# A graph layer and a routed expert layer: a token's inverse root moved to POOL, a projection's copy moved on ACT, biases as one rounded product

## The chip, the cores and the metric

The kernel runs on one core of a Trainium2 chip. The metric is the device time of one execution in microseconds, of which three runs of the kernel before are shown. The core has five instruction streams: PE (matrix products), DVE (vector work), ACT (functions and copies), POOL (here mostly indirect transfers) and SP (it issues transfers). Each stream is in order; between streams there are semaphores only, and here they are all set by hand.

## The reference

For 8192 tokens `x` of 256 numbers and an adjacency matrix `adj` (8192 x 8192, about two neighbours to a row, at most 64 kept):

```
xn  = layernorm(x)
nb  = mean of xn over the kept neighbours of each row
x1  = x + leaky(xn @ W_line.T + b_line) + (leaky(nb @ W_nb.T + b_nb) where a row has neighbours)
xf  = layernorm(x1)
p   = softmax(xf @ gate.T + adaptive_bias); the 8 best of 64 experts, weights renormed
out = x1 + shared_ffn(xf) + sum over the 8 experts of weight * silu_ffn_e(xf), 512 places per expert
```

The change touches the second layer norm's inverse root (`1/sqrt(var + 1e-5)`), the biases `b_line`, `b_nb` and `adaptive_bias`, and the place of one copy.

## The kernel before, in words

There are three stages. A short one normalizes all tokens and stores them (`xn_d`). The **tile loop** then goes over 64 tiles of 128 tokens, and the **expert loop** over 64 experts. The tile loop is a software pipeline: in step n each engine works on tiles n, n-1, n-2, n-3 and n-4 in a fixed order that the source writes out; `i.back(2)` is the tile two steps back. The first 16 and the last 12 steps are unrolled, between them a hardware loop takes 8 steps a round.

In the program's names, a step does this:

- **DVE** searches the signs of a graph row block for its first eight neighbours (`find`, L852, FIND_INDEX8 over 8200 columns). If a row has more than eight, `find_more` (L874, L881) searches again. Then come the inverse of the count (L858), the maximum of the scores of tile n-3, and `graph_layer_and_route`: L929 makes the leaky projection `lz_sb` of tile n-2 out of `ps_z` and its copy `z_sb`, L933 and L944 add it to `x`, L954 and L964 make mean and variance (`mv`). `second_root` computes `rstd` in twelve small instructions (a start value by an integer shift and three Newton steps, L774 to L785), a few of them put between other instructions by the calls of `between()`, the rest behind `base` (L1017). `row_shift` (L998) ends the step, and the next search follows.
- **ACT** turns the graph's integers into signs (`sign`, L619, 8192 columns), copies `ps_z` to `z_sb` (L631, tile n-2), makes exp and tanh, copies the sums to `sums_t` (L651), scales the identity (L656), clears `near` (L612), scales the row (L665, which waits for the shift), and copies `xf_t`, `h_t` and the ranks.
- **PE** transposes the scaled row (L1173), makes ranks, transposes, scores (L1197 and the gate's bias L1199), the hidden products of the shared network (L1209), the transposed sums over neighbours (L1221, L1227), `ps_y` (L1237) and the projection `ps_z`: first the bias (L1246, a row of ones times a row of biases, in fp32), then the weights (L1249).
- **POOL** gathers the neighbours: eight indirect transfers per tile (L507) once DVE's search is done, and more when flags say so.

What orders the work around the change is each engine's own order and these waits: DVE's L929 waits for `z_copied`; ACT's copy waits for `proj_done`; the row's scaling for `shift_done`; PE's L1173 for `xf_done`, which the row's scaling gives.

In the rows below, names of buffers have lost their numbers, and `near` is the block of gathered neighbours, `bank` a bank of PSUM, `ws_sb` a weight of the shared network.

Of the kernel before, what the change touches and what calls it, by code (L numbers as in the profile page):

```python
# [65 lines left out]
def graph_moe_kernel(nc, x, adj, w_nb_t, b_nb, w_line_t, b_line, gate_t, gate_b,  # L66
# [42 lines left out]
    with ctx:  # L109
# [11 lines left out]
        ones_row = sb("ones_row", [1, P])  # L121
# [8 lines left out]
        gate_b_sb = sb("gate_b_sb", [1, E])  # L130
        bias_sb = sb("bias_sb", [1, 2 * D])
# [47 lines left out]
        root_sb = tsb("root_sb", [P, 2])  # L179
# [70 lines left out]
        weights_in = sem("weights_in")  # L250
        spare_out = sem("spare_out")
# [28 lines left out]
        root_link = sem("root_link")  # L280
        count_link = sem("count_link")
# [67 lines left out]
        N_POOLC = 12  # L349
# [10 lines left out]
        def _(sp):  # L360
# [28 lines left out]
            sp.dma_start(gate_b_sb[:, :], gate_b.rearrange("(a n) -> a n", a=1)).then_inc(weights_in, 16)  # L389
            for part, src in enumerate((b_line, b_nb)):  # L390
                sp.dma_start(bias_sb[:, part * D:(part + 1) * D], src.rearrange("(a n) -> a n", a=1))\
                  .then_inc(weights_in, 16)
# [85 lines left out]
        def _(pool):  # L478
# [3 lines left out]
            pool.memset(ones_row[:, :], 1.0).then_inc(c_pool, 1)  # L482
# [7 lines left out]
            pool.iota(slot_numbers[:, :], pattern=[[1, C]], base=0, channel_multiplier=0,  # L490
                      allow_small_or_imprecise_dtypes=True).then_inc(c_pool, 1)
# [19 lines left out]
            pool.nop().then_inc(more_taken, 1)  # L511

# [12 lines left out]
            def step(i, valid):  # L525
# [71 lines left out]
        def _(act):  # L597
# [9 lines left out]
            act.wait_ge(c_pool, N_POOLC)  # L607

# [14 lines left out]
            def step(i, valid):  # L623
                if valid(-1):
                    sign(i.back(-1))
                if valid(2):
                    t = i.back(2)
                    act.wait_ge(proj_done, t.n + 1)
                    if t.at_least(1):
                        act.wait_ge(z_read, t.n)  # L630
                    act.activation(z_sb[:, :], ps_z[:, :], ACT.Copy).then_inc(z_copied, 1)  # L631
# [26 lines left out]
                if valid(-1):  # L658
                    zero_near(i.back(-1))
                if valid(2):  # L660
# [95 lines left out]
        def _(dve):  # L756
# [74 lines left out]
            dve.wait_ge(c_pool, N_POOLC)  # L831

# [88 lines left out]
            def graph_layer_and_route(tg, tr, between):  # L921
# [47 lines left out]
                between()  # L969
# [7 lines left out]
                between()  # L977

            def second_root(t):


                link = Chain(dve, root_link, ROOT * t.n)

                def one():
                    if link.n == 0:
                        dve.wait_ge(mv_done, t.n + 1)
                        if t.at_least(1):
                            dve.wait_ge(xf_done, t.n)
                    if link.n < ROOT:
                        root(link, mv[:, 1:2], rstd[:, :], (root_sb[:, 0:1], root_sb[:, 1:2]), [link.n])  # L990
                return one

            def row_shift(t):

                dve.wait_ge(root_link, ROOT * (t.n + 1))
# [5 lines left out]
            def gate_hidden(t, between):  # L1001
# [4 lines left out]
                between()  # L1006
# [12 lines left out]
            def step(i, valid):  # L1019
# [10 lines left out]
                between = second_root(i.back(2)) if valid(2) else lambda: None  # L1030
                if valid(2) or valid(3):
                    graph_layer_and_route(i.back(2) if valid(2) else None, i.back(3) if valid(3) else None,
                                          between)
                if valid(3):
                    gate_hidden(i.back(3), between)
                between()
# [338 lines left out]
```

## Time and profile before

| what | us |
|---|---|
| median of 3 runs (range) | 2532.93 (2530.5 to 2534.11) |
| the profiled execution: its own time | 2531.84 |
| its span in the profile | 2529.5 |
| tile loop, first search to last (64 searches) | 61.4 to 1272.6 |
| busy in the whole span: PE, DVE, ACT, POOL | 2184.6, 1890.9, 1504.6, 1270.9 |
| mean granted clock of PE, as a share of 2.4 GHz | 0.922 |

The time of an execution contains the span and 2.3 us around it. Busy time counts an engine's instructions but not its waits; a row of the timeline gives the start from the span's first instruction, the length, the engine, the line, the operation with what it writes and reads, and in brackets how long the engine was idle before and who released it. Instructions of one engine overlap a little, so that the next may start before the one ahead has ended. In the table of stretches the granted clock is 1.00 for 2.4 GHz and 0.50 for 1.2 GHz, and a value between is a mean of the two.

### The profile page before, as it was taken

The page shows a single profiled execution, that of the slowest core. Times are in us where ns is not written, and L with a number is a line of the kernel's source. Part 1 is how long each engine was busy: PE and PEld are TensorE (multiplying, and loading weights), DVE is VectorE, ACT ScalarE, POOL GpSimd, SP SyncE. Part 2 cuts the span into 40 slices and gives each one's busy share as a digit, 9 for nine tenths or more (in the row PEclk, how much of TensorE's full clock was granted, in tenths as well). Part 3 has the DMA queues.
Part 4 walks back from the last instruction along what each step waited for, and adds up shares of the span by engine and source line. Part 5 has one row for each costly group of instructions (what it writes and reads, how often), then busy time and mean ns, then how long its engine had stood idle before and what let it go on. Part 6 is the DMA issues. An engine that isn't in the chain of part 4 may idle for free.

```text
span 2529.5 us, 40353 instructions
## 1 busy us (share of the span) xinstructions
PE 2184.6 (86%) x11969; PEld 1733.3 (69%) x11969; DVE 1890.9 (75%) x4223; ACT 1504.6 (59%) x1987; POOL 1270.9 (50%) x1065
## 2 busy tenths in 40 slices
PE   0399939998399679899986999999999999999997
PEld 0266636665266356666665888888888888888886
DVE  6589969989699869899965766666666666666663
ACT  6577637776377467777733555555555555555553
POOL 0344444444445254454422656675656565656564
PEclk9888968888789778899887999999999999999998
DMA  8967737777367647677605666666666666666663
GB/s 348 403 240 297 288 131 282 286 295 285 135 266 297 235 165 312 260 306 302 267 29 172 154 157 155 157 155 159 151 158 152 158 152 158 154 157 154 158 151 36
DMA packets 211901, 523.24 MB, mean 207 GB/s; under 512 B 53154, under 2 KB 154977, under 8 KB 201430
## 3 DMA queue, kind: packets, MB, share of 16 engines
q1 hardware_dynamic: 134406, 428.08, 44.8%
q0 software_dynamic: 77184, 92.56, 19.6%
q8 instruction: 84, 1.38, 0.2%
q14 instruction: 147, 1.20, 0.1%
q10 hardware_dynamic: 80, 0.02, 0.0%
HBM read 510.74 MB, written 63.06 MB: 227 GB/s over the span
## 4 chain that ended last, share of the span: by engine, by line
PE 62%; ACT 12%; DVE 11%; issue 10%; DMA 3%; POOL 1%; DVEq 1%; POOLq 0%; SPq 0%; ACTq 0%
PE bank L1281 14%; PE bank L1283 14%; PE bank L1282 14%; ACT sign_sb L619 9%; PE bank L1209 4%; PE bank L1227 3%; PE bank L1316 2%; PE bank L1190 2%; PE bank L1249 1%; PE bank L1237 1%; PE bank L1197 1%; DVE lz_sb L929 1%; DVE idx_more L881 1%; DVE sign_sb L874 1%; PE bank L1173 1%
## 5 line engine op out<-in xcount | busy, mean ns | idle before, releaser
L507 POOL DMA_INDIRECT near<-xn_d,idx x512 | 517.4, 1010 | 652.0 <-DVE idx L852 418.6
L852 DVE FIND_INDEX8 idx<-ones,sign_sb 128x8 uint32<-128x8200 bf16 x64 | 556.3, 8693 | 0.3 <-issue 0.3
L619 ACT ACTIVATE sign_sb<-adj_sb,minus_half 128x8192 bf16<-128x8192 int32 x64 | 455.3, 7114 | 103.3 <-DVEq L901 82.5
L567 POOL DMA_INDIRECT gathered<-rows_d,slot_ids x256 | 282.5, 1103 | 413.2 <-DVE slot_ids L1077 324.1
L587 POOL DMA_INDIRECT out<-y_sb,add_ids x256 | 430.1, 1680 | 107.6 <-issue 86.1
L700 ACT ACTIVATE silu<-bank 128x512 f32<-128x512 f32 x256 | 152.0, 594 | 446.4 <-PE bank L1283 446.4
L1281 PE MATMUL bank<-slots_high,w_high 128*128 128x512 f32 x1024 | 406.9, 397 | 5.6 <-issue 3.7
L1283 PE MATMUL bank<-slots_high,w_low 128*128 128x512 f32 x1024 | 400.7, 391 | 0.0
L1282 PE MATMUL bank<-slots_low,w_high 128*128 128x512 f32 x1024 | 400.1, 391 | 0.0
L1096 DVE TENSOR_TENSOR eh_sb<-silu,bank 128x512 f32<-128x512 f32 x256 | 175.3, 685 | 262.7 <-ACT silu L700 262.7
L1227 PE MATMUL bank<-mean_diag,near 128*128 128x128 f32 x2048 | 250.4, 282 | 119.6 <-POOLq L541 112.2
L1227 PEld LDWEIGHTS bank<-mean_diag,near 128*128 128x128 f32 x2048 | 243.8, 199 | 121.2 <-POOLq L541 77.6
L1209 PE MATMUL bank<-ws_sb,xf_t 128*128 128x512 f32 x512 | 308.0, 756 | 0.0
L1090 DVE TENSOR_TENSOR w_low<-w_sb,w_high 128x1024 fp32r<-128x1024 f32 x192 | 234.4, 1222 | 90.3 <-ACT w_high L720 89.5
L1281 PE MATMUL bank<-w_high,eh_high 128*128 128x256 f32 x1024 | 295.6, 289 | 2.8 <-issue 2.8
L1282 PE MATMUL bank<-w_low,eh_high 128*128 128x256 f32 x1024 | 290.4, 284 | 0.0
L1283 PE MATMUL bank<-w_high,eh_low 128*128 128x256 f32 x1024 | 290.1, 283 | 0.0
L1281 PEld LDWEIGHTS bank<-slots_high,w_high 128*128 128x128 f32 x1024 | 193.4, 189 | 45.5 <-issue 5.4
L1283 PEld LDWEIGHTS bank<-slots_high,w_low 128*128 128x128 f32 x1024 | 193.0, 189 | 41.6
L1282 PEld LDWEIGHTS bank<-slots_low,w_high 128*128 128x128 f32 x1024 | 193.6, 189 | 38.1
L1209 PEld LDWEIGHTS bank<-ws_sb,xf_t 128*128 128x128 f32 x512 | 118.7, 244 | 137.0 <-issue 135.6
L1281 PEld LDWEIGHTS bank<-w_high,eh_high 128*128 128x128 f32 x1024 | 197.0, 192 | 3.3 <-issue 3.2
(138 smaller groups left out, 3673.9 us busy)
## 6 DMA issues: line engine op xcount, KB each, us to landing
adj_sb<-in_adj SPq DMA_DIRECT2D x64, 4096.0 KB
w_sb<-in_w SPq DMA_DIRECT2D x192, 512.0 KB, 4.2
rows_d<-row SPq DMA_DIRECT2D x64, 160.0 KB, 1.8
sign_sb<-in_x SPq DMA_DIRECT2D x8, 1024.0 KB, 8.1
xn_d<-adj_sb SPq DMA_DIRECT2D x8, 1024.0 KB, 7.9
x_sb<-in_x SPq DMA_DIRECT2D x64, 128.0 KB
xn_sb<-xn_d SPq DMA_DIRECT2D x64, 128.0 KB
near<-xn_d,idx POOLq DMA_INDIRECT x512, 2.1
```

Source lines behind the costliest of these rows:

```text
L507: pool.indirect_dma_start(out=out_ap, out_offset=None, in_=xn_d, in_offset=bass.IndirectOffsetOnAxis(idx_ap, 0), bounds_check=T - 1, oob_i ...
L567: pool.indirect_dma_start(out=gathered[s][:, q, :], out_offset=None, in_=rows_d, in_offset=bass.IndirectOffsetOnAxis(slot_ids[t.slot(4)][: ...
L587: pool.indirect_dma_start(out=out, out_offset=bass.IndirectOffsetOnAxis(add_ids[t.slot(4)][:, q:q + 1], 0), in_=y_sb[t.slot(2)][:, q, :], ...
L619: act.activation(sign_sb[:, i.slot(2), 0:T], adj_sb[:, i.slot(2), :], ACT.Sign, bias=minus_half[:, :], scale=1.0, accum_out=sign_sum[:, i. ...
L852: dve.max_index(idx[s][:, :], ones8[:, :], sign_sb[:, s, :]).then_inc(idx_ready, 1)
L1090: return dve.tensor_tensor(low, value, high.bitcast(fp32), ALU.subtract)
L1096: dve.tensor_tensor(eh_sb[j % 2][:, :], silu_sb[j % 2][:, :], pe_h3[j % 2][:, :], ALU.mult)\
L1209: last = pe.matmul(ps[:, :], lhsT=xf_t[:, h, :], rhs=w[:, h, :], start=(h == 0), stop=(h == DC - 1))
L1227: last = pe.matmul(ps_sums[:, DC + h, :], lhsT=near[:, s, k, h * P:(h + 1) * P], rhs=mean_diag[:, :], start=(k == 0), stop=(k == NBR - 1))
L1281: pe.matmul(ps, lhsT=lh, rhs=rh, start=start, stop=False)
L1282: pe.matmul(ps, lhsT=lh, rhs=rl, start=False, stop=False)
L1283: return pe.matmul(ps, lhsT=ll, rhs=rh, start=False, stop=stop)
```

## The change

- **Root.** The twelve instructions and `between()` leave DVE. POOL adds the epsilon and raises to the power -0.5 (a column of -0.5 is the second operand), behind the fourth of a tile's eight gathers, for the tile two steps back. `row_shift` on DVE waits for `root_done`.
- **Copy.** ACT's copy of `ps_z` is made for tile n-1 behind the clearing of `near`, directly ahead of the row's scaling, where before it was made for tile n-2 behind the Sign pass.
- **Biases.** The three biases are loaded twice, into two partitions (three more loads, 576 columns each row). ACT rounds them, DVE makes the rest (value minus rounded), and one partition holds the rounded part, the other the rest. PE multiplies two partitions of ones with these two in the rounded format `f32r`. PE, ACT and DVE wait for this before the tile loop, ACT ahead of its first Sign pass.

```diff
@@ POOL
+            def second_root(t):
+                pool.wait_ge(mv_done, t.n + 1)
+                apart(pool)
+                pool.tensor_scalar(root_sb[:, :], mv[:, 1:2], EPS, None, ALU.add).then_inc(root_link, 1)
+                pool.wait_ge(root_link, t.n + 1)
+                if t.at_least(1):
+                    pool.wait_ge(xf_done, t.n)
+                apart(pool)
+                pool.tensor_tensor(rstd[:, :], root_sb[:, :], minus_half[:, :], ALU.pow).then_inc(root_done, 1)
...
                     for k in range(NBR):
                         gather(near[:, i.slot(2), k, :], idx[i.slot(2)][:, k:k + 1], near_in[i.slot(2)][k])
+                        if k == 3 and valid(2):
+                            second_root(i.back(2))
+                elif valid(2):
+                    second_root(i.back(2))
@@ ACT
             act.wait_ge(c_pool, N_POOLC)
+            act.wait_ge(weights_in, 16 * 12)
+            act.activation(bias_high[:, :], bias_sb[:, :], ACT.Copy).then_inc(bias_paired, 1)
+            act.activation(ones_pair[:, :], ones_two[:, :], ACT.Copy).then_inc(bias_paired, 1)
...
-                if valid(2):
-                    t = i.back(2)
-                    act.wait_ge(proj_done, t.n + 1)
-                    if t.at_least(1):
-                        act.wait_ge(z_read, t.n)
-                    act.activation(z_sb[:, :], ps_z[:, :], ACT.Copy).then_inc(z_copied, 1)
...
                     zero_near(i.back(-1))
+                if valid(1):
+                    t = i.back(1)
+                    act.wait_ge(proj_done, t.n + 1)
+                    if t.at_least(1):
+                        act.wait_ge(z_read, t.n)
+                    act.activation(z_sb[:, :], ps_z[:, :], ACT.Copy).then_inc(z_copied, 1)
@@ DVE
-                between()
...
             def row_shift(t):
-                dve.wait_ge(root_link, ROOT * (t.n + 1))
+                dve.wait_ge(root_done, t.n + 1)
@@ PE
-                    pe.matmul(ps_scores, lhsT=ones_row[:, :], rhs=gate_b_sb[:, :], start=False, stop=True)\
+                    pe.matmul(ps_scores, lhsT=ones_pair[:, :], rhs=bias_pair[:, 2 * D:2 * D + E], start=False, stop=True)\
...
-                    pe.matmul(ps_z[:, :], lhsT=ones_row[:, :], rhs=bias_sb[:, :], start=True, stop=False)
+                    pe.matmul(ps_z[:, :], lhsT=ones_pair[:, :], rhs=bias_pair[:, 0:2 * D], start=True, stop=False)
```

DVE at the end of a step, from the shared network's gating to the next search. Before:

```order
L1010 SCALAR_TENSOR_TENSOR g_sb<-u_sb,bank 128x512
L781 TENSOR_TENSOR root_sb<-rstd 128x1
L1017 TENSOR_TENSOR base<-bank,x 128x256
L783 SCALAR_TENSOR_TENSOR root_sb<-root_sb 128x1
L785 SCALAR_TENSOR_TENSOR rstd<-root_sb,rstd 128x1
L781 TENSOR_TENSOR root_sb<-rstd 128x1
L783 SCALAR_TENSOR_TENSOR root_sb<-root_sb 128x1
L785 SCALAR_TENSOR_TENSOR rstd<-root_sb,rstd 128x1
L781 TENSOR_TENSOR root_sb<-rstd 128x1
L783 SCALAR_TENSOR_TENSOR root_sb<-root_sb 128x1
L785 SCALAR_TENSOR_TENSOR rstd<-root_sb,rstd 128x1
L998 SCALAR_TENSOR_TENSOR shift<-mv,rstd 128x1
```

and now, with the line numbers of the changed kernel:

```order
L1025 SCALAR_TENSOR_TENSOR u_sb<-tanh_sb,bank 128x512
L1030 SCALAR_TENSOR_TENSOR g_sb<-u_sb,bank 128x512
L1037 TENSOR_TENSOR base<-bank,x 128x256
L1019 SCALAR_TENSOR_TENSOR shift<-mv,rstd 128x1
L880 TENSOR_SCALAR count<-sign_sum 128x1
```

The shift now stands directly behind `base`.

POOL in one step, where before one row `L507 DMA near<-xn_d,idx 128x256 x8` stood between two looks at the flags; now:

```order
L519 DMA near<-xn_d,idx 128x256 x4
L528 TENSOR_SCALAR root_sb<-mv 128x1
L533 TENSOR_TENSOR rstd<-root_sb,minus_half 128x1
L519 DMA near<-xn_d,idx 128x256 x4
L552 TENSOR_LOAD flags
```

The root splits the eight gathers into four and four.

ACT, one step, from the scaled row of one tile to that of the next. Before:

```order
L665 ACTIVATE row<-x,shift,rstd 128x256
L670 ACTIVATE xf_t<-bank 128x256
L676 ACTIVATE h_t<-bank 128x512
L681 ACTIVATE ranks_sb<-bank 64x128
L619 ACTIVATE sign_sb,sign_sum<-adj_sb,minus_half 128x8192
L631 ACTIVATE z_sb<-bank 128x512
L638 ACTIVATE e_sb,e_sum<-bank,neg_max 128x64
L645 ACTIVATE tanh_sb<-bank 128x512
L651 ACTIVATE sums_t<-bank 128x512
L656 ACTIVATE mean_diag<-ident,inv_cnt 128x128
L612 ACTIVATE near<-zeros 128x2048
L665 ACTIVATE row<-x,shift,rstd 128x256
```

and now:

```order
L648 ACTIVATE sign_sb,sign_sum<-adj_sb,minus_half 128x8192
L661 ACTIVATE e_sb,e_sum<-bank,neg_max 128x64
L668 ACTIVATE tanh_sb<-bank 128x512
L674 ACTIVATE sums_t<-bank 128x512
L679 ACTIVATE mean_diag<-ident,inv_cnt 128x128
L641 ACTIVATE near<-zeros 128x2048
L688 ACTIVATE z_sb<-bank 128x512
L694 ACTIVATE row<-x,shift,rstd 128x256
```

The copy to `z_sb` stood behind the Sign pass and stands ahead of the row.

## Rows read from the trace of the kernel before

**Rows 1.** Busy us (count) of PE, PEld, DVE, ACT, POOL, then granted clock, per stretch.

```profile
400.00:600.00 200.00, 183.34 (x872) 126.71 (x872) 181.13 (x448) 148.08 (x149) 89.09 (x90) 0.90 0.74 288
```

**Rows 2.** DVE's searches by source line: ns min/median/max, first and last start.

```profile
L852 DVE FIND_INDEX8 idx<-ones,sign_sb x64: 8686/8693/8704, 61.4 to 1272.6; 128x8 uint32<-128x8200 bf16 x64
...
L881 DVE FIND_INDEX8 idx_more<-ones,sign_sb x3: 8694/8694/8694, 325.8 to 873.4; 128x8 uint32<-128x8200 bf16 x3
```

**Rows 3.** Timeline of DVE: start us, us, line, operation, [idle before <-releaser].

```profile
590.11 8.69 DVE L852 FIND_INDEX8 idx<-ones,sign_sb 128x8 uint32<-128x8200 bf16 x1
...
606.79 8.70 DVE L852 FIND_INDEX8 idx<-ones,sign_sb 128x8 uint32<-128x8200 bf16 x1
615.40 0.15 DVE L858 RECIPROCAL inv_cnt<-cnt 128x1 f32<-128x1 f32 x1
...
617.38 0.69 DVE L929 SCALAR_TENSOR_TENSOR lz_sb<-bank,z_sb 128x512 f32<-128x512 f32 x1 [1.09 <-ACT z_sb L631]
...
619.69 0.18 DVE L964 BATCH_NORM_AGGREGATE mv<-stats 128x2 f32<-128x6 f32 x1
...
621.70 0.42 DVE L1017 TENSOR_TENSOR base<-bank,x 128x256 f32<-128x256 f32 x1
...
623.76 0.16 DVE L998 SCALAR_TENSOR_TENSOR shift<-mv,rstd 128x1 f32<-128x1 f32 x1
...
624.25 8.70 DVE L852 FIND_INDEX8 idx<-ones,sign_sb 128x8 uint32<-128x8200 bf16 x1
```

**Rows 4.** Timeline of PE, two steps in full and the start of an earlier one.

```profile
291.47 0.44 PE L1173 MATMUL bank<-ident,row 128*128 128x128 f32 x2 [1.07 <-ACT row L665]
...
293.51 5.36 PE L1209 MATMUL bank<-ws_sb,xf_t 128*128 128x512 f32 x8
...
592.50 3.70 PE L1209 MATMUL bank<-ws_sb,xf_t 128*128 128x512 f32 x8
...
601.65 1.12 PE L1246 MATMUL bank<-bias_sb,ones_row 1*128 1x512 f32 x2
...
607.14 0.44 PE L1173 MATMUL bank<-ident,row 128*128 128x128 f32 x2 [2.45 <-ACT row L665]
...
624.61 0.44 PE L1173 MATMUL bank<-ident,row 128*128 128x128 f32 x2
```

**Rows 5.** Busy time and granted clock (PEclk) of a fast and of a slow step's start.

```profile
590.46:604.70 14.24, 14.23 (x75) 10.05 (x75) 13.56 (x26) 12.07 (x12) 4.18 (x5) 1.00 0.73 282
...
607.14:616.07 8.93, 8.93 (x26) 5.20 (x26) 8.92 (x7) 7.45 (x4) 3.44 (x4) 0.62 0.55 181
```

**Rows 6.** Timeline of ACT, the same step.

```profile
616.77 0.58 ACT L631 ACTIVATE z_sb<-bank 128x512 f32<-128x512 f32 x1
...
623.95 0.60 ACT L665 ACTIVATE row<-x,shift,rstd 128x256 f32<-128x256 f32 x1 [1.43 <-DVE shift L998]
```

**Rows 7.** The expert loop's rounded product by source line: ns min/median/max.

```profile
L1281 PE MATMUL bank<-slots_high,w_high x1024: 387/389/793, 1352.8 to 2505.0; 128*128 128x512 f32 x171
```

**Rows 8.** Timeline of POOL, the first gathers of the step.

```profile
616.35 1.00 POOL L507 DMA_INDIRECT near<-xn_d,idx  x1 [4.86 <-DVE idx L852]
...
620.26 1.00 POOL L507 DMA_INDIRECT near<-xn_d,idx  x1 [0.30 <-issue]
621.56 0.99 POOL L507 DMA_INDIRECT near<-xn_d,idx  x1 [0.30 <-issue]
```

**Rows 9.** Timeline of POOL at the program's start.

```profile
2.85 0.28 POOL L485 TENSOR_SCALAR_AFFINE_SELECT ident<-ident 128x128 f32<-128x128 f32 x1 [0.24 <-POOL zeros L483]
...
3.87 0.12 POOL L492 IOTA slot_pq<- 128x4 f32 x1
```

**Rows 10.** Timeline of DVE in a step with an extra search.

```profile
675.98 0.42 DVE L1017 TENSOR_TENSOR base<-bank,x 128x256 f32<-128x256 f32 x1 [11.87 <-PE bank L1237]
...
678.12 0.16 DVE L998 SCALAR_TENSOR_TENSOR shift<-mv,rstd 128x1 f32<-128x1 f32 x1 [0.29 <-DVE rstd L785]
```

**Rows 11.** Timeline of ACT at the start of the tile loop.

```profile
81.15 7.12 ACT L619 ACTIVATE sign_sb<-adj_sb,minus_half 128x8192 bf16<-128x8192 int32 x1 [18.42 <-DMA adj_sb<-in_adj]
```

More of the change, by code:

```diff
@@ L129, in graph_moe_kernel @@
         gate_sb = sb("gate_sb", [P, DC, E])
-        gate_b_sb = sb("gate_b_sb", [1, E])
-        bias_sb = sb("bias_sb", [1, 2 * D])
+        bias_sb = sb("bias_sb", [2, 2 * D + E])
+        bias_high = sb("bias_high", [2, 2 * D + E], f32r)
+        bias_low = sb("bias_low", [2, 2 * D + E], f32r)
+        bias_first = sb("bias_first", [2, 2 * D + E])
+        bias_pair = sb("bias_pair", [2, 2 * D + E], f32r)
+        first = sb("first", [2, 1])
+        second = sb("second", [2, 1])
         ws1_sb = sb("ws1_sb", [P, DC, I])
@@ L388, in _ @@
                 sp.dma_start(dst[:, :, :], src.rearrange("(k p) n -> p k n", p=P)).then_inc(weights_in, 16)
[L389 to L392, printed above, removed]
+            for r in range(2):
+                for part, src in enumerate((b_line, b_nb, gate_b)):
+                    sp.dma_start(bias_sb[r:r + 1, part * D:min((part + 1) * D, 2 * D + E)],
+                                 src.rearrange("(a n) -> a n", a=1)).then_inc(weights_in, 16)
             sp.dma_start(rows_d[T:T + C, :].rearrange("(p q) n -> p (q n)", p=P), zeros[:, :])\
@@ L490, in _ @@
             pool.iota(slot_numbers[:, :], pattern=[[1, C]], base=0, channel_multiplier=0,
+                      allow_small_or_imprecise_dtypes=True).then_inc(c_pool, 1)
+            pool.iota(first[:, :], pattern=[[0, 1]], base=1, channel_multiplier=-1,
+                      allow_small_or_imprecise_dtypes=True).then_inc(c_pool, 1)
+            pool.iota(second[:, :], pattern=[[0, 1]], base=0, channel_multiplier=1,
                       allow_small_or_imprecise_dtypes=True).then_inc(c_pool, 1)
@@ L831, in _ @@
             dve.wait_ge(c_pool, N_POOLC)
+            dve.wait_ge(bias_paired, 2)
+            dve.tensor_tensor(bias_low[:, :], bias_sb[:, :], bias_high[:, :].bitcast(fp32), ALU.subtract)\
+               .then_inc(bias_paired, 1)
+            dve.tensor_scalar(bias_first[:, :], bias_high[:, :].bitcast(fp32), first[:, :], None, ALU.mult)\
+               .then_inc(bias_paired, 1)
+            dve.wait_ge(bias_paired, 4)
+            dve.scalar_tensor_tensor(out=bias_pair[:, :], in0=bias_low[:, :].bitcast(fp32), scalar=second[:, :],
+                                     in1=bias_first[:, :], op0=ALU.mult, op1=ALU.add).then_inc(bias_paired, 1)
             rounds = dve.alloc_register("dve_more_rounds")
@@ L919, in row_max, with graph_layer_and_route @@
                    .then_inc(mask_done, 1)
-            def graph_layer_and_route(tg, tr, between):
+            def graph_layer_and_route(tg, tr):
                 if tg:
@@ L976, in graph_layer_and_route @@
                     assert r.n == ROUTE, r.n
[L977 to L991, printed above, removed]
             def row_shift(t):
-                dve.wait_ge(root_link, ROOT * (t.n + 1))
+                dve.wait_ge(root_done, t.n + 1)
                 if t.at_least(1):
@@ L999, in row_shift, with gate_hidden @@
                                          op0=ALU.mult, op1=ALU.mult).then_inc(shift_done, 1)
-            def gate_hidden(t, between):
+            def gate_hidden(t):
                 dve.wait_ge(tanh_done, t.n + 1)
@@ L1029, in step @@
                     flag_full(i)
[L1030 removed]
                 if valid(2) or valid(3):
[L1032 to L1033 removed]
+                    graph_layer_and_route(i.back(2) if valid(2) else None, i.back(3) if valid(3) else None)
                 if valid(3):
[L1035 to L1036 removed]
+                    gate_hidden(i.back(3))
                 if valid(4):
                     add_shared(i.back(4))
[L1039 removed]
                 if valid(2):
[L1041 to L1042 removed]
                     row_shift(i.back(2))
@@ L1149, in _ @@
             pe.wait_ge(c_pool, N_POOLC)
[L1150 removed]
+            pe.wait_ge(weights_in, 16 * 12)
+            pe.wait_ge(bias_paired, 5)
             pe.wait_ge(c_dve, 4)
```

16 lines of the change are left out of this document (7 added, 9 removed).

## The prediction

> **What bounds the kernel now.** I read the table of stretches first. The kernel has a loop over 64 tiles of tokens, to about 1300 us, and an expert loop behind it; the change touches only the first. In the tile loop no engine is full: over 200 us of it DVE is busy 181, PE 183, ACT 148, POOL 89 [rows 1]. So the period must come from a chain that passes between engines, and I looked for that in the order of time. The step is told by DVE's search for neighbours (L852): 64 of them, 8.69 us each, and three extra ones (L881) in steps where a row of the graph has more than eight neighbours [rows 2]. Three searches in a row start at 590.11, 606.79 and 624.25 us [rows 3]: periods of 16.68 and 17.46, mean 17.07. The steps alternate like this along the loop. Of the 63 periods I count 53 ordinary ones, whose mean is this 17.07 too; 4 with a loop branch (about 20.5), 3 with an extra search (about 55) and 3 at the start.
>
> Call E the moment at which DVE is through with the search (615.40, 8.61 us after its start). Then [rows 3] show: DVE waits 1.09 us for the copied projection (L929 at E+1.98, released by ACT's z_sb), mv is ready at about E+4.5, base starts at E+6.30, and only then the rest of the twelve root instructions runs one behind the other, so that the shift starts at E+8.36. The next search starts 0.49 behind the shift. The period is 8.61 + X + 0.49 = 9.10 + X, with X the time from E to the shift: here 17.46, and in the shorter step X was 7.58.
>
> The second chain is PE's. It starts a step when ACT has scaled the row (L665), and ends it with the projection. In the step at 607.14 it waited 2.45 us, and its step then filled 17.47 us to 624.61 [rows 4]; the granted clock of its first 8.93 us averaged 0.62, so that most of them ran at 1.2 GHz, where the step before had 2.4 GHz throughout (1.00) and needed 14.24 us [rows 5]. So PE alternates: wait, slow step, no wait, fast step.
>
> **Part 1: the projection's copy goes ahead of the row's scaling (ACT).** Before, it stands behind the long Sign pass; DVE waits for it in nearly all steps (1.09 us in this one). Now it is made one step earlier and is long there: the wait goes, and what is late next on DVE is the root. The price is a new link: row scaling now stands behind this copy, and the copy behind PE's projection of the preceding step. PE's next step therefore starts no sooner than projection end + copy + row. z_sb took 0.58 us and released DVE at 617.38, the row takes 0.60 [rows 6]; with some 0.04 us between them and a start 0.09 us before the end of the copy, about 1.18 us.
>
> **Part 2: the biases as one rounded product (PE).** L1246 goes from two passes of 512 columns, 1.12 us together [rows 4], to one. The expert loop's rounded product of that width takes 0.389 us [rows 7]; saved 0.7. The gate's bias, 64 columns wide, also goes from two passes to one; I put that at 0.2, an estimate. With the 1.18 of part 1 PE's loop is 14.24 - 0.9 + 1.18 = 14.5 us in a fast step and 17.47 - 1.0 + 1.18 = 17.6 in a slow one, where the passes are longer; 16.1 as a mean of the two.
>
> **Part 3: the root as an addition and a power on POOL.** Twelve instructions leave DVE; by the order of the program the shift then follows base directly. Without them and without the wait of 1.09, DVE would reach the shift at about E + 6.30 - 1.09 - 0.14 + 0.34 = E+5.4. But now it waits for POOL, and POOL does the root behind the fourth gather: gathers start at E+0.95 and every 1.30 us, the fourth ends at 621.26, the next instruction starts 0.30 later at E+6.16 [rows 8]. mv is there by then. The addition: 0.15, as POOL's other small instructions (0.12 for 128x4). The wait of POOL on its own result: 0.24, the idle time of L485 behind the instruction it waits for [rows 9]. The power has no row. From below it is POOL's iota of 128x4, 0.12 [rows 9]; from above, for as far as this kernel has rows, the gather, 1.00 [rows 8], the longest thing that POOL does in a step. For one element per partition it is nearer to the small row, but a power is more work than a fill: I take 0.55, the middle. The signal to DVE, 0.10. X = 6.16 + 0.15 + 0.24 + 0.55 + 0.10 = 7.20, the period 9.10 + 7.20 = 16.30. That is over PE's mean of 16.1, so POOL's place in the order sets it. DVE waits there about 1.8 us: most of what the removed instructions free is not gained.
>
> The Trainium skill (GPSIMD Engine Reference, section Engine selection) speaks against such a move: elementwise work with two inputs is about twice as slow there as on VectorE, and VectorE is to be used. By that page, as an estimate from DVE's 0.16 us, the power would take 0.32 and the sum come 13 us lower; POOL's own small row (0.12, against 0.16 for DVE's shift) does not show the factor, though it has no such input.
>
> The later four gathers move by about 1.0 us. PE needs the last one only at its sums, and POOL was idle 4.86 us before the first gather of the step [rows 8]: covered. If that cover were gone, the 1.0 us would come onto every period.
>
> **The sum.** Ordinary steps and those with a loop branch: 57 x (17.07 - 16.30) = 43.9 us. In the three steps with an extra search DVE waits for PE's sums, and then ran eight root instructions between base (675.98) and shift (678.12) [rows 10]; of these 2.1 us, 0.3 stay, so 3 x 1.8 = 5.4; POOL, whose release PE's sums themselves wait for, has its root by then. At the start ACT now waits for all weights before the first Sign, until about 69 us, ends it and the zeroing some 9 us later, and its second Sign is held to 81.15 by the second block of the graph anyway [rows 11]: 0, though 2.5 us of margin is little, and 3 more small loads stand ahead of that block (up to 1 us). The tail I also set to 0: less root, but PE's new link. The expert loop has no part in it. Total 49.3 us. The profiled execution took 2531.84 (0.04% under the median of 2532.93), so 2531.8 - 49.3 = **2482.5 us**.
>
> **Bounds.** Power 0.12 and no gap behind the gather: X = 6.4, but then PE's loop binds at about 16.1, or less if its clock stays up: 2464 at 16.0. Power 1.00 and 0.2 more of signals: X = 7.85, a period of 16.95, about 2520.
>
> **Rivals.**
> (a) PE's new link becomes the bound, and the time is longer. Place: projection, copy, row, transposes of the row. For it: the clock fell not only behind 2.45 us of waiting but in a step that had waited 1.07 us before 291.47, whose eight h1/h3 products took 5.36 us [rows 4]; 1.18 us of waiting is now built into every step. Against it: those products lost 1.7 us (3.70 at the full clock), about half of what a slow step loses, and with every second step slow the mean is 16.1. If every step ran slow, the period would be 17.6: 57 x 0.53 = +30 us, less 5.4, about 2557. It decides from a share of slow steps of 0.83, where 14.5 + 3.1 x share passes 17.07. Chance 0.11.
> (b) The power is a long routine. From 1.3 us on X passes 7.97 and nothing is gained; at 2.0 us the period is 17.75 and the time 2565. For it: no row of this kernel shows POOL compute anything of the kind. Against it: one element per partition. Chance 0.08 for slower by more than can be told.
> (c) The change only swaps waits: X at 7.8 to 8.1, because signals and dispatch between gathers cost more than in the first microseconds of the program. 2518 to 2533. Chance 0.10.
> (d) POOL's two instructions are held up by DVE. As mechanism here: they start while DVE runs an instruction that reads two tensors, and wait for its end, at most the 0.48 us of the second x1 addition; X = 7.7, about 2510. Against it: at E+6.16 DVE has only its own wait left, and the gathers take 1.00 us next to any DVE instruction [rows 8]. Chance 0.04. The Trainium skill (Perfetto Trace Analysis, section Optimizing Scalar/DVE Operations) states that the two share a port of the SBUF, so that moving work between them might not help.
> (e) Better than forecast, under 2464: a power as short as an iota, and a clock that stays up as PE waits less. Chance 0.07.
>
> **How the numbers follow.** The forecast (periods of 16.0 to 16.7) has 0.60. Range 2464 to 2540: it holds the forecast, (c), (d), and the weak ends of (a) and (b); outside lie (e) and some 0.12 of slower cases. A difference of 0.2%, 5 us, is about what a measurement of this kernel can tell from none. Faster: forecast, (d), (e) and a third of (c), 0.74. Same: the rest of (c), 0.07. Slower: 0.19.
>
> **What would show it.** In the profile after: L929 starts within 1 us of E with no wait on ACT; the shift waits for POOL's power, about 7.2 us behind E; the power's row between the fourth and fifth gather, 0.1 to 1.2 us; periods near 16.3; PE waits for the row 1.2 us or more in every step. The reasoning is wrong if the shift does not wait for POOL, if ordinary periods differ between steps by PE's clock, or if the gain lies outside the tile loop.

## The result, and the profile after

The changed kernel takes 2503.15 us in the median of 4 runs (2500.61 to 2505.81), the kernel before on the same chip 2533.52 (2530.5 to 2537.63): a ratio of 0.9879, 95% interval 0.9866 to 0.9892. The gain is 30.4 us, where 49.3 were forecast. The profiled execution went from 2531.84 to 2500.61.

The stretch that answers to [rows 1], busy us by engine, then granted clock, DMA share and GB/s:

```profile
400.00:600.00 200.00, 177.81 (x878) 125.61 (x877) 170.29 (x337) 153.34 (x157) 108.45 (x120) 0.91 0.78 302
```

DVE is 11 us less busy in it, POOL 19 us more. The step in the order of time, from the timeline of the changed kernel (columns as in [rows 3]); E, the search's end, is at 604.31:

```profile
595.70 8.69 DVE L889 FIND_INDEX8 idx<-ones,sign_sb 128x8 uint32<-128x8200 bf16 x1
...
605.11 0.68 DVE L966 SCALAR_TENSOR_TENSOR lz_sb<-bank,z_sb 128x512 f32<-128x512 f32 x1
...
607.39 0.18 DVE L1001 BATCH_NORM_AGGREGATE mv<-stats 128x2 f32<-128x6 f32 x1
...
609.25 1.00 POOL L519 DMA_INDIRECT near<-xn_d,idx  x1 [0.30 <-issue]
610.27 0.24 POOL L528 TENSOR_SCALAR root_sb<-mv 128x1 f32<-128x1 f32 x1
610.69 0.57 POOL L533 TENSOR_TENSOR rstd<-root_sb,minus_half 128x1 f32<-128x1 f32 x1 [0.17 <-POOL root_sb L528]
...
609.19 0.42 DVE L1037 TENSOR_TENSOR base<-bank,x 128x256 f32<-128x256 f32 x1
611.29 0.16 DVE L1019 SCALAR_TENSOR_TENSOR shift<-mv,rstd 128x1 f32<-128x1 f32 x1 [1.69 <-POOL rstd L533]
...
611.47 0.60 ACT L688 ACTIVATE z_sb<-bank 128x512 f32<-128x512 f32 x1 [1.40 <-PE bank L1264]
611.79 8.69 DVE L889 FIND_INDEX8 idx<-ones,sign_sb 128x8 uint32<-128x8200 bf16 x1
...
611.96 0.59 ACT L694 ACTIVATE row<-x,shift,rstd 128x256 f32<-128x256 f32 x1
...
609.01 0.50 PE L1261 MATMUL bank<-bias_pair,ones_pair 2*128 2x512 f32 x1
...
612.60 0.44 PE L1188 MATMUL bank<-ident,row 128*128 128x128 f32 x2 [1.18 <-ACT row L694]
```

Read it against [rows 3]: the leaky projection starts at E+0.80 and no longer waits for ACT; mv is ready at about E+3.3; the addition starts behind the fourth gather at E+5.96 and the power ends at E+6.95; the shift, with `base` long done, is at E+6.98 (before, E+8.36), released by the power. The next search is 0.50 behind it, a period of 16.09. PE waits 1.18 us for the row, as it does now in nearly every step.

All 63 periods of the profiled executions, and what lies around them, give a ledger (span -30.6 us):

| part | before | after | change, us | forecast |
|---|---|---|---|---|
| start of program to fourth search | 120.5 | 126.2 | +5.8 | 0 |
| 53 ordinary steps, mean | 17.08 | 16.31 | -40.9 | -40.8 |
| 3 steps with an extra search, together | 164.7 | 161.2 | -3.5 | -5.4 |
| 4 steps with the loop branch, mean | 20.52 | 21.52 | +4.0 | -3.1 |
| last search to the expert loop's first product | | | -3.1 | 0 |
| expert loop | | | +7.2 | 0 |

The ordinary steps came as forecast. Start, extra steps, branch steps and expert loop fell 22.0 us short of it, the tail gave 3.1 more. Three of these rows in the changed kernel's profile; first the start (timeline of ACT and DVE):

```profile
68.64 0.68 ACT L635 ACTIVATE bias_high<-bias_sb 2x576 fp32r<-2x576 f32 x1 [14.67 <-DMA bias_sb<-in_gate_b]
...
69.43 7.11 ACT L648 ACTIVATE sign_sb<-adj_sb,minus_half 128x8192 bf16<-128x8192 int32 x1
...
109.99 0.09 DVE L889 MATCH_VALUE_LOAD idx<-ones,sign_sb 128x8 bf16 x1 [10.70 <-PE bank L1242]
```

The first search went from 61.35 to 77.05, since ACT's first Sign waits for the weights; but the second starts at the same 88.7 in both. The loss comes at the third, which waits 10.70 us for PE's sums: the first tile's gathers start at 86.78 (before at 71.09), PE waits four times for their landing (12.3 us), and the search starts at 110.07 in place of 99.97. Almost half of that is made good by the fourth.

At the branch of the tile loop (timeline of DVE, end of step 23):

```profile
507.36 0.16 DVE L1019 SCALAR_TENSOR_TENSOR shift<-mv,rstd 128x1 f32<-128x1 f32 x1 [1.70 <-POOL rstd L533]
512.75 0.15 DVE L880 TENSOR_SCALAR count<-sign_sum 128x1 f32<-128x1 f32 x1 [5.24 <-issue]
```

Nothing in the profile releases DVE here; instruction transfers of 8 KB run shortly before it goes on (510.46 and 512.39 us). The four stops took 3.1 to 3.6 us before (13.4 together) and take 4.7 to 6.1 now (21.2). They ended at E+11.2 to 11.7 before and end at E+11.9 to 13.3 now, though DVE comes to them some 0.9 us sooner: what was saved ahead of the stop, the stop took. In the expert loop PE has such stops at the loop's branch (table of waits, 1360 to 2500 us: total, times, longest):

```profile
PE bank L1296 <- issue: 11.4, 8, 2.8
```

Before it was 3.7 us in 4 waits, one to a round. The longest of the eight, 2.85 us at 2478.1, is not the branch's: the kernel before has it too, at 2508.7, behind the end of this stretch. Without it 8.5 us in 7 waits stand against 3.7 in 4.

### The profile page after: what moved, and what is told of

Read it like the earlier page. It is cut to its first block, busy times and chain, and to the rows that moved or that the text cites. A ratio compares the mean times of both kernels' runs of the same rounds, so it can differ in the third digit from the quotient of the medians.

```text
span 2498.9 us, 39058 instructions
## 1 busy us (share of the span) xinstructions
PE 2115.9 (85%) x11841; PEld 1705.2 (68%) x11841; DVE 1795.1 (72%) x3458; ACT 1508.7 (60%) x1989; POOL 1338.1 (54%) x1195
## 4 chain that ended last, share of the span: by engine, by line
PE 53%; DVE 21%; issue 11%; POOL 9%; DMA 3%; ACT 2%; POOLq 1%; DVEq 1%; SPq 0%; ACTq 0%
DVE idx L889 16%; PE bank L1296 15%; PE bank L1298 14%; PE bank L1297 14%; POOL near L519 7%; PE bank L1331 2%; PE bank L1242 2%; PE bank L1224 2%; POOL rstd L533 1%; DVE idx_more L918 1%; DVE sign_sb L911 1%; DMA near<-xn_d,idx 1%; PE bank L1252 1%; DMA sign_sb<-in_x 1%; ACT sign_sb L648 1%
## 5 line engine op out<-in xcount | busy, mean ns | idle before, releaser
L519 POOL DMA_INDIRECT near<-xn_d,idx x512 | 526.7, 1029 | 551.2 <-DVE idx L889 271.4
L1296 PE MATMUL bank<-slots_high,w_high 128*128 128x512 f32 x1024 | 407.6, 398 | 11.7 <-issue 8.5
L1242 PE MATMUL bank<-mean_diag,near 128*128 128x128 f32 x2048 | 255.8, 285 | 131.4 <-POOLq L563 108.1
L1224 PE MATMUL bank<-ws_sb,xf_t 128*128 128x512 f32 x512 | 297.9, 736 | 0.0
```

The lines of the kernel that those rows point to most:

```text
L519: pool.indirect_dma_start(out=out_ap, out_offset=None, in_=xn_d, in_offset=bass.IndirectOffsetOnAxis(idx_ap, 0), bounds_check=T - 1, oob_i ...
L1224: last = pe.matmul(ps[:, :], lhsT=xf_t[:, h, :], rhs=w[:, h, :], start=(h == 0), stop=(h == DC - 1))
L1242: last = pe.matmul(ps_sums[:, DC + h, :], lhsT=near[:, s, k, h * P:(h + 1) * P], rhs=mean_diag[:, :], start=(k == 0), stop=(k == NBR - 1))
L1296: pe.matmul(ps, lhsT=lh, rhs=rh, start=start, stop=False)
```

## The experiments

Times are medians; each ratio is to the kernel before on the same chip, with its 95% interval. Line numbers are those of each kernel.

**1. The root back on DVE**, with copy and biases as changed.

```diff
 DVE
+                between()
...
-                dve.wait_ge(root_done, t.n + 1)
+                dve.wait_ge(root_link, ROOT * (t.n + 1))
 POOL
-                        if k == 3 and valid(2):
-                            second_root(i.back(2))
```

> The changed kernel with the root back on DVE (twelve instructions, interleaved as before); the copy stays ahead of the row, the biases stay a rounded product. Theory (the copy's move and the root's move remove the same wait, so that either alone gives most of the gain): L929's counterpart starts at E+0.8 as in the changed kernel, the shift follows at about E+7.2 without a wait for POOL, ordinary period 16.3 against a median of 16.17 in the changed kernel, time 3 to 12 us over it, about 2510. Rival (the root's move to POOL is what gained): ordinary period near 17.0, time about 2530.

2518.05 us, 0.9941 (0.9924 to 0.9959). Ordinary periods: median 16.36, mean 16.47. The copy and the biases alone bring the ordinary step most of the way, as the theory had it; the root's move saves another 0.16 us a step in the mean, and in the time about 15 us (0.0062 of 2533), a little more than the 3 to 12 expected. DVE's stops at the branch end at E+10.9 to 11.9 here, where they did before the change, though it comes to them as early as in the changed kernel (E+7.1 to 8.0): an earlier arrival alone gained nothing.

**2. The copy back behind the Sign pass**, with root and biases as changed.

```diff
 ACT
                     sign(i.back(-1))
+                if valid(2):
+                    t = i.back(2)
...
+                    act.activation(z_sb[:, :], ps_z[:, :], ACT.Copy).then_inc(z_copied, 1)
...
                     zero_near(i.back(-1))
-                if valid(1):
-                    t = i.back(1)
...
-                    act.activation(z_sb[:, :], ps_z[:, :], ACT.Copy).then_inc(z_copied, 1)
```

> The changed kernel with the projection's copy back behind the Sign pass, for the tile two steps back; the root stays on POOL, the biases stay a rounded product. Theory: DVE again waits for the copy (to about E+1.4 to 1.9), but reaches the shift by E+6.3 at the latest, and POOL's power still sets it at E+7.0: median of ordinary periods 16.1 to 16.2 as in the changed kernel, and PE's wait of 1.17 us in every step goes. Time within 6 us of the changed kernel. Rival (the copy's move is what gained): X grows by the wait of 0.5 to 1.1, ordinary period 16.7 to 17.2, time 2530 or more.

2506.43 us, 0.989 (0.9872 to 0.9909); ordinary median 16.17, the changed kernel's. Once POOL's place sets the shift, DVE's wait for the copy only fills time in which it would wait for POOL: the moves of root and copy are in the main two ways to remove the same microsecond, not two gains. No run has the biases alone, so what either move is worth to the kernel before stays open. PE's wait for the row, which was expected to go, only fell from 91.8 us in 59 waits to 67.9 in 43 (130 to 1235 us). The ordinary mean is 16.46, since PE waited 39.3 us for gathers (18 waits, 9.9 in 4 in the changed kernel), of which more below.

**3. The biases back in fp32**, with root and copy as changed.

```diff
 PE
-                    pe.matmul(ps_z[:, :], lhsT=ones_pair[:, :], rhs=bias_pair[:, 0:2 * D], start=True, stop=False)
+                    pe.matmul(ps_z[:, :], lhsT=ones_row[:, :], rhs=bias_sb[:, :], start=True, stop=False)
 ACT
-            act.wait_ge(weights_in, 16 * 12)
-            act.activation(bias_high[:, :], bias_sb[:, :], ACT.Copy).then_inc(bias_paired, 1)
```

> The changed kernel with the biases as before (one partition, fp32, two passes); root on POOL and copy ahead of the row stay. Theory (PE's loop with its new link is close behind POOL's): PE's loop grows by 0.9 to about 15.5 in fast and 18.5 in slow steps, mean 17.0, which is over 16.17: median of ordinary periods 16.6 to 17.0, 25 to 45 us more in the tile loop, less about 6 us at the start since ACT's first Sign no longer waits for the weights; time 2520 to 2540. Rival (PE's loop has slack): median of ordinary periods stays 16.17 and only the start changes, time about 2497.

2513.61 us, 0.9919 (0.99 to 0.9938): the rounded product is worth about 10 us net, between the theory's 2520 to 2540 and the rival's 2497. Ordinary steps: median 16.76; DVE waits for POOL's root in 24 steps only (53 in the changed kernel), in the others for PE or ACT: with the longer product PE's loop binds in most. The first search is back at 61.3. In the expert loop the stalls shrink: without the wait at the end, 3.2 us of waits on "issue" in 3 waits, and three of the four branch steps 1.1 to 1.5 us over the others, as before the change; the fourth is 3.7 over. So the bias edit lengthens the branch of the expert loop, which it does not touch.

**4. The rounding of the biases behind the first Sign**, else as changed.

```diff
 ACT
-            act.wait_ge(weights_in, 16 * 12)
-            act.activation(bias_high[:, :], bias_sb[:, :], ACT.Copy).then_inc(bias_paired, 1)
...
             zero_near(Tile(0, 0))
+            act.wait_ge(weights_in, 16 * 12)
+            act.activation(bias_high[:, :], bias_sb[:, :], ACT.Copy).then_inc(bias_paired, 1)
```

> The changed kernel with the rounding of the biases moved on ACT behind the first Sign pass and the first clearing, on DVE behind the first step, and PE's wait for it to the first projection. Theory (5.8 us of the missing gain were lost at the start, as the first search and the first gathers came 16 us later and their landing met the graph's loads): first search back at 61 us, third at about 100, time 4 to 7 us under the changed kernel. Rival (the start is held by the loads of the graph alone): first search earlier, fourth unchanged, time within 2 us.

2505.43 us, 0.9882 (0.9864 to 0.9901). The first search is at 61.5 again and the fourth at 121.6, 4.7 us ahead of the changed kernel's, so the cause of the start's row is shown. The time does not show it (4 to 7 us were expected): in the profiled execution three steps (7, 10, 59) became 3 us longer, behind gathers that landed late, and the tail and the expert loop took another 6.7 us.

**5 and 6. Empty instructions ahead of the loops**, to shift the code of PE and DVE.

```diff
 DVE
+            for _ in range(48):
+                dve.nop(nofuse=True)
             run_steps(dve, STEPS, NT, LAG, step)
 PE
+            for _ in range(128):
+                pe.nop(nofuse=True)
             run_steps(pe, E + ELAG, E, ELAG, expert)
```

> The changed kernel with 128 empty instructions put into PE's stream ahead of the expert loop, and 48 into DVE's ahead of the tile loop; nothing else. Theory L: the steps at the loop branches became longer because the edits shortened the streams of PE and DVE, so that the branch and its target lie otherwise against the blocks in which instructions are fetched. The 128 put the expert loop's PE code back by about what the shorter bias products had removed: its four branch steps fall from 2.3 to 3.3 us over the others to 1.0 to 1.5, 7 us in all. The 48 on DVE are a guess at a better place for the tile loop: its branch steps go from 21.5 to about 20.5 us, or at least change. Rival M: these steps became longer through the load on the transfers, whatever the code's position: both stay within 0.3 us of the changed kernel's (21.5; +2.3 to +3.3). In ratio to the kernel before L gives about 0.984, M 0.988.

> The changed kernel with 64 empty instructions into PE's stream ahead of the expert loop, and 96 into DVE's ahead of the tile loop; nothing else. Theory L (position of the code): the costs of the branch steps differ from those with 128 and 48, in some steps by over 0.5 us; which way is not forecast. Rival M (load on the transfers): they stay as in the changed kernel, 21.5 us in the tile loop and 2.3 to 3.3 us over the others in the expert loop.

2502.95 us, 0.9891 (0.9876 to 0.9906), and 2503.3, 0.9896 (0.9881 to 0.9911). The tile loop's branch steps stay at 21.68 and 21.71 us. In the first, the sum of PE's waits in the expert loop is the changed kernel's to the tenth:

```profile
PE bank L1298 <- issue: 11.4, 8, 2.8
```

The single branch steps of the expert loop differ from the changed kernel's by up to 0.9 us in both directions, more than M's 0.3, and no shift brought back 1.2. The theory that these amounts of shift undo the loss falls; that the position matters in another way, as L had it for experiment 6, is not excluded by two values.

**7 and 8. The root behind the second gather**, with the copy as changed (7) and behind the Sign pass (8, the edit of experiment 2 on top).

```diff
-                        if k == 3 and valid(2):
+                        if k == 1 and valid(2):
                             second_root(i.back(2))
```

> The changed kernel with POOL's root behind the second gather of eight, not the fourth. Theory S (POOL's place in the order sets the period): the root would be ready 2.6 us sooner, at about 4.5 us behind the end of the search, but it needs the variance, which is there at about 3.5; DVE then reaches the shift at about 5.4 without a wait on POOL, and what binds next is PE with its link to the copy. Period 15.3 to 16.0 in place of 16.2, the time 10 to 45 us under the changed kernel. Rival G (the gathers' landing has become the bound): six gathers are now held up behind the root in place of four, PE waits for them, the period stays at 16.1 or more and the time within 8 us of the changed kernel.

> The changed kernel with POOL's root behind the second gather and with the projection's copy behind the Sign pass, where it stood before. Theory P (PE's link to the copy is the next bound once the root is early): without the link PE has 1.2 us more in each step, but DVE waits 1.0 us for the copy; X comes to about 6.4 and the period to 15.5 to 16.0, less than with the copy moved if PE's link binds there. Rival Q (DVE's wait for the copy is worth more than PE's link): 0.3 us a step more than with the copy moved, 15 us in the time.

2579.18 us, 1.0186 (1.017 to 1.0202), and 2658.31, 1.0518 (1.0491 to 1.0545). Rival G had the place, nothing had the size: 76 and 155 us slower than the changed kernel. DVE no longer waits for POOL, and single steps take 15.4 us as S wanted; but every second or third takes 20 to 24. Such a step of experiment 7 in the timeline (gathers on POOL, SyncE's load of the next block of the graph, PE's sums):

```profile
739.88 1.00 POOL L519 DMA_INDIRECT near<-xn_d,idx  x1 [0.30 <-issue]
740.65 0.35 SPq L383 DMA_DIRECT2D adj_sb<-in_adj  x1
741.18 0.99 POOL L519 DMA_INDIRECT near<-xn_d,idx  x1 [0.30 <-issue]
...
750.38 1.01 PE L1242 MATMUL bank<-mean_diag,near 128*128 128x128 f32 x3 [6.71 <-DMA near<-xn_d,idx]
```

The 4 MB load is issued between the seventh and the eighth gather, and PE, which needs the eighth too, goes on only 9.2 us after its start. I took this distance (start of the load's issue minus start of the eighth gather) in all ordinary steps whose landing the trace records (half of them in experiments 7 and 8). Changed kernel: load 1 to 2 us behind the last gather, landing 2.5 us in the median (24 steps); within 1 us, 5.8 (14 steps, two of them at 2.2 and 2.3). Before: 1.4 us or more behind in every step, landing 2.1 in the median and 3.6 at most. Experiment 7: within 1 us behind or ahead, 7.9 to 9.1 (9 steps). Experiment 8: ahead, 8.3 to 12.2 (9 steps). In experiment 2 the distance has a median of 0.9 us. A shorter period brings load and last gather together. This is theory D below.

**9, 10 and 11. SyncE issues the load earlier.** It needs only the Sign pass that frees its buffer, but stood behind three stores. In 9 that alone; in 10 with the root behind the second gather; in 11 also with the copy behind the Sign pass.

```diff
             x_load(Tile(0, 0))
+            adj_load(Tile(0, 2))
             def step(i, valid):
-                if valid(-2):
-                    adj_load(i.back(-2))
                 if valid(-1):
                     x_load(i.back(-1))
+                if valid(-3):
+                    adj_load(i.back(-3))
```

> The changed kernel with SyncE's load of the next graph block issued ahead of the three stores of the step, so that it starts when the Sign pass has freed its buffer (about 0.9 us behind the end of the search) and not some 12 us later. Theory D (the last gather of a tile lands late where the 4 MB load of the graph is issued within 1 us of it; 5.5 to 5.8 us against 2.1 to 2.5): the load is now through, or nearly so, when the last gather is issued, its landing stays under 3 us, the single long steps (4 to 10) go and ACT's Sign no longer waits for its block; 5 to 15 us under the changed kernel. Rival H: the load runs into all eight gathers in place of the last, their landing gets longer and the time is the same or up to 30 us longer.

> The changed kernel with the root behind the second gather and the graph block's load issued early. Theory D: the 76 us that the root behind the second gather cost came from the last gather, which then stood ahead of or at the load's issue and landed 8 us late in every second step; with the load out of the way the ordinary period falls to 14.9 to 15.8 us (DVE's shift at 5.4 us behind the search with no wait on POOL, PE's loop of 14.6 fast and 17.6 slow), and the time to 2445 to 2480. Rival H: the gathers land late behind the load all the same, and the period stays over 16.

> As the run before with the projection's copy behind the Sign pass, where it stood before the change. Theory P: PE's link of 1.2 us is gone, DVE waits some 1.0 us for the copy, X is about 6.4 and the period about 15.5: the copy's move is worth 0 to 0.5 us a step once the root is early, 2450 to 2490. Theory Q (the copy's move is worth nothing): within 8 us of the run before.

9: 2519.09 us, 0.9941 (0.9924 to 0.9958). 10: 2502.08, 0.9873 (0.9853 to 0.9894). 11: 2491.36, 0.9828 (0.9809 to 0.9847), faster than both kernels. Against 7 and 8 the early load gives back 77 and 167 us, and the ordinary periods fall from 17.81 to 15.98 and from 19.19 to 15.86 us: D holds for what made these two slow, and G's cause, the six gathers held up behind the root, falls. D's numbers for 10 were missed all the same (14.9 to 15.8 us and 2445 to 2480). In the table of waits, 130 to 1235 us, PE's for gathers. Experiment 7, then 10:

```profile
PE bank L1242 <- DMA near<-xn_d,idx: 96.7, 21, 6.7
```

```profile
PE bank L1243 <- DMA near<-xn_d,idx: 32.4, 34, 2.8
```

The long waits are gone, a short one stands in about half the steps. In 11 the copy's old place is better by 11 us, nearer to P than to Q, though P's 15.5 us and 2450 to 2490 were just missed.

D missed for 9, where a gain was forecast; rival H (the same or up to 30 us longer) had the time and what it named. The load now meets the gathers ahead of the last. The trace records no landing of the eighth gather in 9, 10 and 11; in 9 the second to fifth land in 8.7 to 11.3 us (medians). In the list of issues the median over all recorded gathers is 2.5 us in the changed kernel (there the eighth alone), 9.6 in 9, and in 11:

```profile
near<-xn_d,idx POOLq DMA_INDIRECT x512, 8.8
```

That does not lengthen the ordinary steps of 9: PE's waits for gathers are many but short (28.4 us in 30, longest 2.3), ACT no longer waits for its block, and these steps are 0.07 us shorter. But the four branch steps went from 21.52 to 24.16 us and the three with an extra search from 53.7 to 58.1, 24 us together; 10 and 11 pay 19 and 21. There the load now runs during DVE's stop at the branch and during the extra gathers. In 9, DVE's waits at the branch:

```profile
DVE count L881 <- issue: 30.6, 4, 8.5
```

where the changed kernel had 21.2 in 4. And the extra gathers, in the list of issues of 10 (last number: median us to landing), 2.7 in the changed kernel:

```profile
near<-xn_d,idx_more POOLq DMA_INDIRECT x24, 7.2
```

So the stop at the tile loop's branch is longest where most is transferred meanwhile: SyncE's queue moved 281 to 419 GB/s in these four (7.3 to 8.5 us each), 58 to 249 in the changed kernel's (4.7 to 6.1), 71 to 86 before the change (3.1 to 3.6). In experiment 8 two of the stops began late, at E+12.5 and E+15.7, with nothing on that queue, and took 3.5 and 3.7 us: the stop does not just last to a fixed moment of the step.

**12. The load held back until the last gather is issued**, on the kernel of experiment 8.

```diff
 POOL
+                    pool.nop(nofuse=True).then_inc(gathers_issued, 1)
 SyncE
                 if valid(-2):
+                    if valid(1):
+                        sp.wait_ge(gathers_issued, i.n)
+                        apart(sp)
                     adj_load(i.back(-2))
```

> The kernel with the root behind the second gather and the projection's copy behind the Sign pass (2658 us), with one thing added: SyncE issues the next graph block's load only once POOL has issued the last of the tile's eight gathers, by a signal behind them; the load stands in its old place in SyncE's order. Theory D (the load, issued next to the last gather, makes that gather land 8 to 12 us late): the load now always comes 1.2 us or more behind the last gather's start, landings stay under 3.5 us, the ordinary period falls from 19.2 to 15.4 to 16.0 us, the steps with an extra search and with the loop branch return to about 53.7 and 22 (with the early load 58.0 and 23.5), and the time is 2460 to 2485. Rival K: the load now comes so late that ACT's Sign waits for its block, the ordinary period stays at 16.2 or more and the time at 2495 or more. Rival H (landings are long for another reason, such as the root between the gathers): the time stays over 2550.

2672.11 us, 1.0551 (1.0524 to 1.0578): none of D's numbers, and the time that rival H gave (over 2550). The timeline shows why this is no test of D (gathers and load in one step):

```profile
784.22 1.00 POOL L523 DMA_INDIRECT near<-xn_d,idx  x1 [0.30 <-issue]
784.57 0.35 SPq L384 DMA_DIRECT2D adj_sb<-in_adj  x1
785.26 0.35 SPq L416 DMA_DIRECT2D x_sb<-in_x  x1
785.52 1.00 POOL L523 DMA_INDIRECT near<-xn_d,idx  x1 [0.30 <-issue]
```

The load goes out 0.95 us ahead of the last gather's start though it waits for the empty instruction behind that gather: the signal came first. The distance between load and gather, half of the steps at or below 0, is that of experiment 8, and so is the time. A wait for the gather's landing was not tried.

## Why the prediction was right, and where it was not

- **The bound.** Right: DVE's search plus X, with X set by POOL's place in the order. The shift waits for the power at E+6.98 (forecast 7.20); the ordinary mean is 16.31 against 16.30. That it fits so closely is luck, as two small errors cancel: the median step, 16.17, is 0.13 shorter than forecast, but a few steps were longer than it (step 4 by 4.1, when a gather landed late; 28 and 55 by 1.5, when POOL stopped 1.94 us between the first two gathers, for no releaser that the profile shows). PE's loop was put too long: at a mean of 16.1 it was to bind next, but experiment 10 has the same work and link on PE and an ordinary mean of 15.98, with a median of 15.63.
- **The total.** The gain is 30.4 us where the sum had 49.3. The time still lies in the range, near what periods of 16.7 would have given (2505), but that width was meant for the period and the rivals and not for the terms below that missed; that it sufficed is luck. Two of its bounds are 1 us off in the sum (57 x 1.07 + 5.4 gives 2465 and not 2464; a period of 16.9 gives 2517 and not the 2518 of (c)), on which nothing hangs.
- **The power.** 0.57 us, forecast 0.55 from bounds of 0.12 and 1.00. Rival (b) falls. The addition took 0.25 (forecast 0.15), the self-wait 0.17 (0.24). The Trainium skill (GPSIMD Engine Reference, section Engine selection) puts two-input elementwise work on that engine at about twice VectorE's time; the estimate of 0.32 from it was too low against the measured 0.57. That section gives the factor for two inputs; the addition reads one tensor, so its 0.25 against 0.15 for DVE's row of the same kind and size (L880) does not bear on it.
- **PE's link, rival (a).** Forecast 1.18 us, measured 1.18 in the step shown; PE waits before nearly every row, 94.8 us in 60 waits to the last search (median 1.17), and the granted clock of the stretch was 0.91 (before 0.90). The rival falls.
- **Rival (d).** In experiment 7 the power ran at 733.76 for 0.57 us beside DVE's gating product (733.53 to 734.21), of a tensor and a bank of PSUM: no hold there. The Trainium skill (Perfetto Trace Analysis, section Optimizing Scalar/DVE Operations) warns that the two engines share a port; in these rows it cost nothing, as the power took at most 0.58 us in every run that has it, and no row has the power beside a DVE instruction that reads two tensors of the SBUF.
- **Part 1, the copy.** It removes DVE's wait as described, but experiment 2 shows that its move was worth nothing measurable beside the root's (3 us, with intervals that overlap). The prediction put the two moves into one sum and so got the size right without telling them apart.
- **The later four gathers, "covered".** This failed for single steps: PE waited for gathers in 4 of them, 9.9 us, before the change in none. The cover was counted on POOL; what counts is the distance of the last gather from the graph's load, which fell from a median of 3.0 us to 1.4.
- **The start, "0, though 2.5 us of margin is little".** The margin was looked for on ACT's second Sign, which indeed did not move. What was late was the first tile's gathers, and with them PE's sums and the third search: +5.8. Experiment 4 shows it.
- **The loop-branch steps, counted with the ordinary ones.** +4.0 in place of -3.1. DVE's stop there grew by 7.8 us in four rounds. It took back what was saved ahead of it (experiment 1), and is longest where most is transferred meanwhile (experiment 9). Why it ends 1.0 us later still than in experiment 1 is open: in two of the four stops the traffic was no heavier than before the change.
- **The expert loop, "no part in it".** +7.2, in the four branch steps alone, and experiment 3 shows the bias edit as its cause. The way from one to the other is open: two shifts of the code left it as it was.
- **The steps with an extra search.** -3.5 for -5.4, a size.

## What to carry to other kernels

Price a move at the engine that receives it, by its place in that engine's order: here the root's place behind the fourth gather set the period, and two edits that remove the same wait are counted once. Before a step is shortened, look at which transfers will then meet: moving the root two gathers forward freed the period and cost 76 us, because a 4 MB load came next to the last small gather (experiments 7 and 10). Loop branches and the program's start need rows of their own in the sum, since an edit elsewhere can change them.

## What the runs showed of the hardware

- An indirect gather that started within 1 us ahead of the issue of a 4 MB load landed 5.8 us later in the median (changed kernel) or 7.9 to 9.1 (experiment 7), one up to 1.7 us behind it 8.3 to 12.2 (experiment 8), and one 2 us or more ahead of it 2.1 in the median.
- While such a load was under way, gathers landed in 8.7 to 11.3 us (experiment 9, medians of the second to fifth).
- An empty instruction that stands behind an indirect gather on POOL signalled before that gather's row began, by 0.95 us in the step shown (experiment 12).
- DVE stopped 3.1 to 8.5 us at a loop branch, longest where most was being transferred, though not by that alone (4.7 us at 58 GB/s on SyncE's queue, 3.1 at 86); PE's stop in the expert loop went from 4 waits in four rounds to 7 after an edit outside that loop.
